# Exact attention over 3,136 keys: the order of a query tile's score pairs, weighted sums and maxima

## The chip, the core and the metric

The kernel runs on one core of a Trainium2 chip. A core has TensorE (PE: matrix products, results in PSUM; its weight loads, PEld, run beside it), VectorE (DVE), ScalarE (ACT), GpSimd (POOL, which works on SBUF alone here) and DMA queues. Each engine works through its own list of instructions in order and waits at semaphores for the others. PSUM has eight banks of 128 partitions by 512 floats. The metric is the device time of one execution in microseconds (us); 2514.32 us before (median of 3 runs, 2513.51 to 2514.39).

## The reference

Four 224x224 pictures become 56x56 = 3,136 tokens of 64 channels; a Swin tower of two blocks, then global attention with one head over all 3,136 tokens of a picture, then eight gated experts. The change touches the attention alone:

```
h = _layernorm(x, ln1_g, ln1_b)
q, k, v = jnp.split(h @ qkv_w + qkv_b, 3, axis=-1)
attn = jnp.einsum('bnc,bmc->bnm', q, k) + bias_table[rel_idx]
attn = jax.nn.softmax(attn, axis=-1) * scale
out = jnp.einsum('bnm,bmc->bnc', attn, v) @ proj_w + proj_b
```

The relative bias depends on the distance of key and query alone, clipped at 1,023; all keys beyond that distance on one side share one entry, which the softmax lets drop out.

## The kernel before

Attention is a loop over 28 query tiles `U` (4 images x 7 tiles of 448 queries, `UNITS`, `QT`, `HALF`). A tile meets its image's 25 tiles of 128 keys as 13 *pairs* `k` (pair 12 is one key tile, split by query). Scores stand keys down, queries across, so a pair fills two PSUM banks; three such pairs of banks turn round (`two_banks(place)`, `place % 3`), the other two banks are `X` (side work) and `O` (the outputs that the weighted sums build up). A *score item* is one pair's product. Each query tile has 18 of them, in the places 0 to 17 of `SCORE_ORDER`:

- `ahead(U + 1, k)`: all 13 pairs of the **next** tile, without its maxima, so that the maximum over all keys is known before the exponentials. DVE runs the maxima (`maxima`, L1403 to L1411). Pairs 0 to 7 are also *kept*: ACT copies them to SBUF (`keep_scores`, L1327 for the second key tile, L1329 for the first; DVE and ACT take the two banks crosswise).
- `again(U, k)`: pairs 8 to 12 of **this** tile a second time, now less the maxima (they have been added to the queries' constant row); ACT takes their exponentials straight out of PSUM (`exponentials`, L1339, L1341).

A place may only be filled when the item three places before has left its banks (`free_banks`, `held`). The kept pairs are lowered by the maxima on POOL in SBUF (L1314) and then their exponentials are taken on ACT (`stored_exponentials`, L1333). For each pair a *weighted sum* `weighted(U, k)` (L1232, L1235) multiplies the exponentials with the values into `O`.

The *maxima's chain* of a tile: the last maxima; `join_maxima` on DVE (L1418); `turn_maxima` on PE (four transposes, L1208); a reduction and a widening on DVE (L1424, L1427, `widen_maxima`); `spread_maxima` on PE (four transposes, L1216, into `X`); `take_spread` on DVE (a copy for POOL, L1432, and two one-partition additions to the queries, L1433 and L1434). Only then POOL can lower the kept pairs and `again` can start.

Side work through `X`: `query_side` (the queries of tile U + 2, L1193, taken by DVE in L1373) and, for the first tile of an image, `value_side` (the image's values in four parts, L1199, taken in L1378 and L1381). `evacuate` (L1441) reads `O` after a tile's last weighted sum. For a picture's query tiles 4, 5 and 6 DVE adds a bias in PSUM to 1, 5 and 8 of the first key tiles (`late_keys`, L1392) before maxima and copy.

The order on every engine is written out by hand, as three loops over `U` (PE, ACT, DVE) that must agree, and by the tables `AHEAD_ORDER`, `WEIGHTED_ORDER`, `SCORE_ORDER`, from which the waits are counted. Nothing schedules them.

Of the kernel before, what the change touches and what calls it, by code (L numbers as in the profile page):

```python
# [27 lines left out]
TP = 2 * HW  # L28
# [52 lines left out]
    "maxima_spread": "VectorE: minus its maxima, on every partition",  # L81
# [79 lines left out]
def build(nc, img, out, d):  # L161

    ctx = ExitStack()
    with ctx:
# [769 lines left out]
        with ExitStack() as part:  # L934
# [161 lines left out]
            AHEAD_ORDER = (0, 1, 8, 2, 3, 4, 9, 5, 6, 10, 7, 11, 12)  # L1096
            WEIGHTED_ORDER = (8, 9, 0, 1, 10, 2, 3, 4, 11, 5, 6, 7, 12)
            SCORE_ORDER = (0, 1, 8, -8, 2, -9, 3, 4, -10, 9, 5, 6, 10, 7, 11, 12, -11, -12)
# [39 lines left out]
            def value_parts(U):  # L1138

                return [(U // QT, i) for i in range(4)] if U and U % QT == 0 else []  # L1140

            def side(U, x):

                before = 8
                for V in range(U):
                    before += (V + 2 < UNITS) + len(value_parts(V)) + 2 * (V + 1 < UNITS)
                return before + (0, len(value_parts(U)), (U + 2 < UNITS) + len(value_parts(U)),
                                 (U + 2 < UNITS) + len(value_parts(U)) + 1)[x]

            SIDES = side(UNITS, 0)  # L1150

            with nc.Block() as block:
                @block.tensor
                def _(e):
# [22 lines left out]
                    def ahead(U, k, place):  # L1177
                        if U < UNITS:
                            free_banks(U - 1, place)
                            if k == 0:  # L1180
                                e.wait_ge(on["side_taken"].sem, on["side_taken"].at(side(U - 2, 1) + 1 if U > 1 else U + 1))
                            scores(U, k, place).then_inc(on["scored_ahead"].sem, 1)

                    def again(U, k, place):
                        free_banks(U, place)
                        if k == 8:
                            e.wait_ge(on["side_taken"].sem, on["side_taken"].at(side(U - 1, 3) + 1 if U else 8))
                        scores(U, k, place).then_inc(on["attn_scored"].sem, 1)
# [14 lines left out]
                    def turn_maxima(U):  # L1203
                        if U < UNITS:
                            e.wait_ge(on["side_taken"].sem, on["side_taken"].at(side(U - 1, 2) if U else 6))
# [5 lines left out]
                    def spread_maxima(U):  # L1211
                        if U < UNITS:
                            e.wait_ge(on["side_taken"].sem, on["side_taken"].at(side(U - 1, 3) if U else 7))
                            e.wait_ge(on["maxima_widened"].sem, on["maxima_widened"].at(U + 1))
                            for i in range(4):
                                last = e.transpose(X[:, TP * i:TP * (i + 1)], wide[:, i], ident[0:TP, 0:TP])  # L1216
                            last.then_inc(on["side_ready"].sem, 1)

                    def weighted(U, k):
                        b, n = U // QT, HALF // 2  # L1220
                        if k == 8:
                            e.wait_ge(on["attn_evacuated"].sem, on["attn_evacuated"].at(U))
                            e.wait_ge(on["side_taken"].sem, on["side_taken"].at(side(U, 1)))
# [18 lines left out]
                    ahead(0, 1, 1)  # L1242
                    ahead(0, 8, 2)
                    ahead(0, 2, 4)
                    for i in range(2):
                        value_side(0, i, i + 1, (X, O)[i])
                    ahead(0, 3, 6)
                    ahead(0, 4, 7)
                    ahead(0, 9, 9)
                    ahead(0, 5, 10)  # L1250
                    for i in range(2, 4):
                        value_side(0, i, i + 1, (X, O)[i % 2])
                    ahead(0, 6, 11)
                    ahead(0, 10, 12)
                    ahead(0, 7, 13)
                    ahead(0, 11, 14)
                    ahead(0, 12, 15)
                    turn_maxima(0)
                    spread_maxima(0)
                    for U in range(UNITS):  # L1260
                        ahead(U + 1, 0, 0)
                        for b, i in value_parts(U)[0:1]:
                            value_side(b, i, side(U, 0) + i, X)
                        ahead(U + 1, 1, 1)
                        for b, i in value_parts(U)[1:2]:
                            value_side(b, i, side(U, 0) + i, X)
                        ahead(U + 1, 8, 2)
                        for b, i in value_parts(U)[2:3]:
                            value_side(b, i, side(U, 0) + i, X)
                        again(U, 8, 3)  # L1270
                        ahead(U + 1, 2, 4)
                        for b, i in value_parts(U)[3:4]:
                            value_side(b, i, side(U, 0) + i, X)
                        again(U, 9, 5)
                        if U + 2 < UNITS:
                            query_side(U + 2, side(U, 1), X)
                        weighted(U, 8)
                        weighted(U, 9)
                        weighted(U, 0)
                        weighted(U, 1)  # L1280
                        ahead(U + 1, 3, 6)
                        ahead(U + 1, 4, 7)
                        again(U, 10, 8)
                        ahead(U + 1, 9, 9)
                        ahead(U + 1, 5, 10)
                        weighted(U, 10)
                        weighted(U, 2)
                        weighted(U, 3)
                        weighted(U, 4)
                        ahead(U + 1, 6, 11)  # L1290
                        ahead(U + 1, 10, 12)
                        ahead(U + 1, 7, 13)
                        ahead(U + 1, 11, 14)
                        ahead(U + 1, 12, 15)
                        again(U, 11, 16)
                        again(U, 12, 17)
# [21 lines left out]
                def _(e):  # L1318
# [16 lines left out]
                    def exponentials(U, k, place):  # L1335
                        e.wait_ge(on["attn_scored"].sem, on["attn_scored"].at(AGAIN * U + k - 7))
                        e.wait_ge(on["attn_weighted"].sem, on["attn_weighted"].at(PARTS * U + max(k - 10, 0)))
# [6 lines left out]
                    for k, place in ((0, 0), (1, 1), (2, 4), (3, 6), (4, 7), (5, 10), (6, 11), (7, 13)):  # L1344
                        keep_scores(0, k, place)
                    for U in range(UNITS):
                        keep_scores(U + 1, 0, 0)
                        keep_scores(U + 1, 1, 1)
                        exponentials(U, 8, 3)
                        keep_scores(U + 1, 2, 4)  # L1350
                        exponentials(U, 9, 5)
# [3 lines left out]
                        keep_scores(U + 1, 4, 7)  # L1355
                        exponentials(U, 10, 8)
                        stored_exponentials(U, 2)
                        keep_scores(U + 1, 5, 10)
                        stored_exponentials(U, 3)
                        stored_exponentials(U, 4)  # L1360
                        keep_scores(U + 1, 6, 11)
                        stored_exponentials(U, 5)
                        keep_scores(U + 1, 7, 13)
                        exponentials(U, 11, 16)
                        exponentials(U, 12, 17)
                        stored_exponentials(U, 6)
                        stored_exponentials(U, 7)

                @block.vector
                def _(e):  # L1370
# [42 lines left out]
                    def join_maxima(U):  # L1413
                        if U < UNITS:
                            e.wait_ge(on["maxima_running"].sem, on["maxima_running"].at(PARTS * (U + 1)))
                            if U:
                                e.wait_ge(on["side_ready"].sem, on["side_ready"].at(side(U - 2, 2) + 1 if U > 1 else 7))
                            e.tensor_tensor(joined[:], running[:, 0], running[:, 1], ALU.max).then_inc(on["maxima_joined"].sem, 1)  # L1418

                    def widen_maxima(U):  # L1420
                        if U < UNITS:
                            count = side(U - 1, 2) if U else 6
                            e.wait_ge(on["side_ready"].sem, on["side_ready"].at(count + 1))
                            e.tensor_reduce(out=least[:], in_=X[0:TP, :].rearrange("i (x k) -> i x k", x=4), axis=AX, op=ALU.max,  # L1424
                                            negate=True).then_inc(on["side_taken"].sem, 1)
                            e.wait_ge(on["side_taken"].sem, on["side_taken"].at(count + 1))
                            e.tensor_copy(wide, least[:].unsqueeze(2).broadcast_to([TP, 4, 128])).then_inc(on["maxima_widened"].sem, 1)  # L1427

                    def take_spread(U):
                        e.wait_ge(on["side_ready"].sem, on["side_ready"].at(side(U - 1, 3) + 1 if U else 8))  # L1430
                        e.wait_ge(on["stored_shifted"].sem, on["stored_shifted"].at(STORED * U))
                        e.tensor_copy(spread[:], X[:, 0:HALF]).then_inc(on["maxima_spread"].sem, 1)  # L1432
# [14 lines left out]
                    maxima(0, 1, 1)  # L1447
                    maxima(0, 8, 2)
                    maxima(0, 2, 4)
                    for i in range(2):  # L1450
                        take_values(0, i, i + 2, (X, O)[i])
                    maxima(0, 3, 6)
                    maxima(0, 4, 7)
                    maxima(0, 9, 9)
                    maxima(0, 5, 10)
                    for i in range(2, 4):
                        take_values(0, i, i + 2, (X, O)[i % 2])
                    maxima(0, 6, 11)
# [453 lines left out]
```

## Time and profile before

| | us |
|---|---|
| median of 3 runs | 2514.32 |
| the profiled execution, its own time | 2518.19 |
| its span, first to last instruction | 2516.3 |
| PE busy | 2066.5 (82%) |
| DVE busy | 1721.0 (68%) |
| ACT busy | 1391.7 (55%) |
| POOL busy | 1312.3 (52%) |

The attention lasts from about 1,180 to 2,140 us of the span. Busy time of PE includes the time that a product takes to run out of the array, and overlaps the next product, so it says little on how many more products would fit; the starts of the products say that. Granted clock is the share of TensorE's full speed of 2.4 GHz: 1.00, or 0.50 where it runs at 1.2 GHz.

### The profile page before, as it was taken

How to read it: one execution, taken by the hardware profiler on the slowest of the kernel's cores; microseconds unless marked ns; L12 is line 12 of the kernel's file. 1: busy time of each engine (PE TensorE's matmuls, PEld its weight loads, DVE VectorE, ACT ScalarE, POOL GpSimd, SP SyncE). 2: the span in 40 equal slices, each digit the busy share in tenths (PEclk: the TensorE clock that was granted, in tenths of full speed). 3: DMA queues.
4: the chain of work that ended last, by engine and by line, in shares of the span. 5: the costliest groups of instructions: out<-in, count | busy, mean ns of one | idle time of the engine just before them, and what ended most of it. 6: DMA issues, size and time to landing. Idle time of an engine off the chain costs nothing. (4 is left out here: it accounts for less than half of the span.)

```text
span 2516.3 us, 43939 instructions
## 1 busy us (share of the span) xinstructions
PE 2066.5 (82%) x15732; PEld 969.0 (39%) x15732; DVE 1721.0 (68%) x3431; ACT 1391.7 (55%) x2295; POOL 1312.3 (52%) x678
## 2 busy tenths in 40 slices
PE   3259999895599988775888888888888887799997
PEld 0035555443355544333333333233333332444443
DVE  4559999775699996666666555666565654587774
ACT  1146666564467664565554555555455555456564
POOL 4746666424566655224554444555534555266655
PEclk9999999897699997896998999899899989799999
DMA  1000000000000000002000000000000000000000
GB/s 25 4 0 1 0 0 0 3 1 5 1 1 0 0 0 1 4 13 51 1 1 0 1 1 1 1 1 1 1 1 1 1 1 1 14 8 12 12 8 16
DMA packets 8630, 12.07 MB, mean 5 GB/s; under 512 B 4072, under 2 KB 6173, under 8 KB 8253
## 3 DMA queue, kind: packets, MB, share of 16 engines
q1 hardware_dynamic: 8508, 10.48, 1.6%
q8 instruction: 73, 1.20, 0.2%
q14 instruction: 49, 0.39, 0.1%
HBM read 4.05 MB, written 3.21 MB: 3 GB/s over the span
## 5 line engine op out<-in xcount | busy, mean ns | idle before, releaser
L1314 POOL TENSOR_TENSOR store<-store,spread 128x896 f32<-128x896 f32 x224 | 458.7, 2082 | 481.3 <-DVE spread L1432 471.4
L547 POOL TENSOR_TENSOR kbd<-ksb,heads 64x3136 f32<-64x3136 f32 x70 | 387.6, 5537 | 221.9 <-ACT ksb L634 221.9
L1403 DVE TENSOR_TENSOR running<-bank,running 128x448 f32<-128x448 f32 x392 | 230.9, 621 | 205.5 <-PE bank L1169 188.1
L246 POOL TENSOR_TENSOR stat<-stat,neghalf 112x8 f32<-112x8 f32 x98 | 164.3, 1676 | 253.8 <-DVE stat L227 249.7
L1327 ACT COPY store<-bank 128x448 f32<-128x448 f32 x224 | 119.2, 532 | 302.6 <-PE bank L1169 293.6
L1169 PE MATMUL bank<-qp,kno 64*128 64x448 f32 x896 | 212.5, 588 | 46.1 <-ACT store L1329 31.1
L1169 PE MATMUL bank<-qp,kno_late 64*128 64x448 f32 x896 | 214.4, 593 | 43.7 <-ACT store L1329 28.0
L584 PE MATMUL bank<-kbd,qwin 113*64 113x392 f32 x1072 | 225.0, 525 | 1.5 <-DVE P L699 1.0
L1232 PE MATMUL bank<-store,vst 128*64 128x448 f32 x896 | 202.1, 560 | 17.0 <-ACT store L1333 17.0
L693 DVE TENSOR_REDUCE mx<-bank 128x8 f32<-128x392 f32 x268 | 150.0, 560 | 82.8 <-PE bank L584 82.4
L1333 ACT ACTIVATE store<-store 128x896 f32<-128x896 f32 x224 | 204.6, 957 | 2.1 <-POOL store L1314 2.1
L592 PE MATMUL bank<-ident,P 128*128 128x128 f32 x1024 | 155.3, 284 | 32.4 <-DVE P L710 32.3
L659 ACT ACTIVATE P<-P 128x392 f32<-128x392 f32 x265 | 143.8, 543 | 55.4 <-DVE P L699 55.4
L1329 ACT COPY store<-bank 128x448 f32<-128x448 f32 x224 | 119.9, 535 | 91.8 <-DVE running L1403 59.9
L1716 ACT ACTIVATE ehid<-bank,cols_sb 128x896 f32<-128x896 f32 x112 | 113.0, 1009 | 98.8 <-PE bank L1774 98.8
L258 PE MATMUL bank<-ident,normed 112*64 112x112 f32 x336 | 70.3, 390 | 116.4 <-DVE normed L233 105.9
L710 DVE TENSOR_TENSOR P<-P,bank 128x392 f32<-128x392 f32 x265 | 149.6, 564 | 9.1
L699 DVE TENSOR_TENSOR P<-bank,mx 128x392 f32<-128x392 f32 x268 | 149.0, 556 | 0.1
L592 PEld LDWEIGHTS bank<-ident,P 128*128 128x128 f32 x1024 | 109.1, 142 | 103.2 <-DVE P L710 75.3
L704 DVE TENSOR_REDUCE total<-P 128x8 f32<-128x392 f32 x265 | 145.8, 550 | 0.0
L663 ACT COPY pT<-bank 128x512 f32<-128x512 f32 x256 | 142.9, 584 | 3.5 <-PE bank L592 0.4
L1169 PEld LDWEIGHTS bank<-qp,kno 64*128 64x128 f32 x896 | 83.0, 193 | 155.4 <-DVE running L1403 71.2
(187 smaller groups left out, 3855.5 us busy)
## 6 DMA issues: line engine op xcount, KB each, us to landing
out<-xr SPq DMA_DIRECT2D x28, 112.0 KB
kno<-kno SPq DMA_DIRECT2D x2, 784.0 KB, 7.3
kno_late<-kno_late SPq DMA_DIRECT2D x2, 784.0 KB, 7.2
px<-in_x SPq DMA_DIRECT2D x4, 196.0 KB
ew<-in_ew SPq DMA_DIRECT2D x3, 256.0 KB, 3.7
biasT<-in_ext SPq DMA_DIRECT2D x1, 704.0 KB
qwin<-in_ident SPq DMA_DIRECT2D x32, 9.4 KB
w<-in_w SPq DMA_DIRECT2D x6, 64.0 KB, 2.1
```

The source lines that it names most:

```text
L246: e.tensor_tensor(stat[:, 1, :], stat[:, 2, :], neghalf[:], ALU.pow).then_inc(on["rstd_ready"].sem, 1)
L547: e.tensor_tensor(kbd[0:C, k], ksb[:, :, 0:WN].unsqueeze(2).broadcast_to([C, NW, NH, WN]), heads[:].unsqueeze(1).unsqueeze(3).broadcast_to ...
L584: last = e.matmul(S[g % 2][64 * a:64 * a + 64, 0:NH * WN], qwin[:, k, s], kbd[:, k, s].rearrange("c h t -> c (h t)"), start=True, stop=True)
L592: last = e.transpose(T[g % 2][:, 128 * hp:128 * hp + 128], P[:, 4 * k + g, 2 * hp:2 * hp + 2].rearrange("q h t -> q (h t)"), ident[:])
L693: e.tensor_reduce(out=mx[:, g % 2], in_=S[g % 2][:, 0:NH * WN].rearrange("q (h t) -> q h t", h=NH), axis=AX, op=ALU.max).then_inc(on["maxi ...
L699: e.tensor_tensor(P[:, 4 * k + g, :, 0:WN], S[g % 2][:, 0:NH * WN].rearrange("q (h t) -> q h t", h=NH), mx[:, g % 2].unsqueeze(2).broadcas ...
L710: e.tensor_tensor(P[:, 4 * k + g, :, 0:WN], P[:, 4 * k + g, :, 0:WN], inverse[:, g % 2].unsqueeze(2).broadcast_to([128, NH, WN]), ALU.mult ...
L1169: last = e.matmul(M[:, half, 0:HALF], keys(b)[at, 128 * (2 * k + half):128 * (2 * k + half + 1)], qp[at, U % 3], start=True, stop=True)
L1232: last = e.matmul(O[C * half:C * half + C, 0:HALF], vst[:, 2 * k + half], E[:, half], start=k == 8, stop=False)
L1314: e.tensor_tensor(kept(U, k), kept(U, k), spread[:].unsqueeze(1).broadcast_to([128, 2, HALF]), ALU.add).then_inc(on["stored_shifted"].sem, 1)
L1333: e.activation(kept(U, k), kept(U, k), ACT.Exp).then_inc(on["stored_exponentials"].sem, 1)
L1403: last = e.tensor_tensor(running[:, half], M[:, half, 0:HALF], running[:, half], ALU.max)
```

## The change

The same instructions on the same data, in another order on PE, ACT and DVE; one copy goes from DVE to ACT. What is different in a tile's round:

- The 18 score items stand in six groups of three. Behind the first stand the spreading of the maxima and the last two sums of the tile before; behind the others the sums of pair 8; 0 and 1; 2 and 3; 9, 4 and 5; 10, 6 and 11. Before, it was six items, the query product and four sums; five items and four sums; seven items and two sums; the turning; three sums; the spreading.
- The last two sums of a tile (pairs 7 and 12) are issued in the next round, behind its first three items.
- `spread_maxima` and what follows it stand in the next round too: DVE widens the maxima first, then takes items 0 and 8 of the next tile, then lowers the queries.
- The spread maxima are copied to SBUF by ACT (`spread_out`), behind its copies of item 0; DVE's `lower_queries` waits for that copy.
- The parts of a new image's values come in the order 2, 0, 1, 3, and only the sum that needs a part waits for it.

```
-            SCORE_ORDER = (0, 1, 8, -8, 2, -9, 3, 4, -10, 9, 5, 6, 10, 7, 11, 12, -11, -12)
+            SCORE_ORDER = (0, 8, 1, 2, -8, 9, 3, -9, 10, 4, -10, 5, 6, -11, 7, 11, -12, 12)
...
 (PE)
                     for U in range(UNITS):
                         ahead(U + 1, 0, 0)
...
+                        ahead(U + 1, 8, 1)
+                        ahead(U + 1, 1, 2)
+                        spread_maxima(U)
+                        if U:
+                            weighted(U - 1, 7)
+                            weighted(U - 1, 12)
+                        if new_image(U):
+                            value_side(U // QT, 2, side(U, "v2"), X)
+                        ahead(U + 1, 2, 3)
+                        again(U, 8, 4)
+                        ahead(U + 1, 9, 5)
+                        if new_image(U):
+                            value_side(U // QT, 0, side(U, "v0"), X)
+                        weighted(U, 8)
+                        ahead(U + 1, 3, 6)
+                        again(U, 9, 7)
+                        ahead(U + 1, 10, 8)
                         if U + 2 < UNITS:
+                            query_side(U + 2, side(U, "queries"), X)
                         weighted(U, 0)
                         weighted(U, 1)
...
+                        ahead(U + 1, 11, 15)
+                        again(U, 12, 16)
+                        ahead(U + 1, 12, 17)
+                        weighted(U, 10)
+                        weighted(U, 6)
                         weighted(U, 11)
-                        weighted(U, 5)
                         turn_maxima(U + 1)
-                        weighted(U, 6)
-                        weighted(U, 7)
-                        weighted(U, 12)
-                        spread_maxima(U + 1)
...
 (ACT)
+                    def spread_out(U):
+                        e.wait_ge(on["side_ready"].sem, on["side_ready"].at(side(U, "spread") + 1))
+                        e.wait_ge(on["stored_shifted"].sem, on["stored_shifted"].at(STORED * U))
+                        e.copy(spread[:], X[:, 0:HALF]).then_inc(on["maxima_spread"].sem, 1)
...
                         keep_scores(U + 1, 0, 0)
-                        keep_scores(U + 1, 1, 1)
-                        exponentials(U, 8, 3)
-                        keep_scores(U + 1, 2, 4)
+                        spread_out(U)
+                        keep_scores(U + 1, 1, 2)
+                        keep_scores(U + 1, 2, 3)
+                        exponentials(U, 8, 4)
...
 (DVE)
-                        take_spread(U)
+                        widen_maxima(U)
                         maxima(U + 1, 0, 0)
...
+                        maxima(U + 1, 8, 1)
+                        lower_queries(U)
+                        maxima(U + 1, 1, 2)
                         if U:
                             evacuate(U - 1)
```

On **PE**, round the end of a tile, before (`bank<-ident,joined` turns the maxima, `bank<-ident,normed` spreads them, `bank<-qp,kno` are score items, two such products each, `vst` products are weighted sums, `kno,score` the queries):

```order
L1232 MATMUL bank<-pexp,vst 64x448 x2
L1232 MATMUL bank<-store,vst 64x448 x2
L1208 MATMUL bank<-ident,joined 112x128 x4
L1232 MATMUL bank<-store,vst 64x448 x4
L1235 MATMUL bank<-pexp,vst 64x224 x2
L1216 MATMUL bank<-ident,normed 128x112 x4
L1169 MATMUL bank<-qp,kno 128x448 x12
L1193 MATMUL bank<-kno,score 128x448
```

and now:

```order
L1235 MATMUL bank<-pexp,vst 64x448 x2
L1235 MATMUL bank<-store,vst 64x448 x2
L1235 MATMUL bank<-pexp,vst 64x448 x2
L1209 MATMUL bank<-ident,joined 112x128 x4
L1170 MATMUL bank<-qp,kno 128x448 x6
L1216 MATMUL bank<-ident,normed 128x112 x4
L1235 MATMUL bank<-store,vst 64x448 x2
L1238 MATMUL bank<-pexp,vst 64x224 x2
L1170 MATMUL bank<-qp,kno 128x448 x6
L1235 MATMUL bank<-pexp,vst 64x448 x2
```

Three items (x6) now stand between turning and spreading, where two and a half sums stood; the last sums (pairs 7 and 12) follow the spreading, and the round's first run of six items with the query product is cut into two threes with those sums between.

On **DVE** at the same place before (`running<-bank` are maxima, `kno<-bank` is `evacuate`, `qp<-qp` lowers the queries):

```order
L1418 TENSOR_TENSOR joined<-running 128x448
L1424 TENSOR_REDUCE least<-bank 112x4
L1427 COPY normed<-least 112x512
L1432 COPY spread<-bank 128x448
L1433 TENSOR_TENSOR qp<-qp,bank 1x448
L1434 TENSOR_TENSOR qp<-qp,bank 1x448
L1405 COPY running<-bank 128x448 x2
L1441 COPY kno<-bank 128x56x8
L1403 TENSOR_TENSOR running<-bank,running 128x448 x2
L1408 TENSOR_TENSOR running<-bank,running 128x896
```

and now:

```order
L1431 TENSOR_TENSOR joined<-running 128x448
L1436 TENSOR_REDUCE least<-bank 112x4
L1439 COPY normed<-least 112x512
L1418 COPY running<-bank 128x448 x2
L1421 TENSOR_TENSOR running<-bank,running 128x896
L1443 TENSOR_TENSOR qp<-qp,bank 1x448
L1444 TENSOR_TENSOR qp<-qp,bank 1x448
L1416 TENSOR_TENSOR running<-bank,running 128x448 x2
L1451 COPY kno<-bank 128x56x8
L1416 TENSOR_TENSOR running<-bank,running 128x448 x2
```

The copy of the spread maxima is gone from DVE; items 0 and 8 come between widening and lowering, and item 1 and `evacuate` before item 2.

On **PE**, the middle of a tile's round before, from the query product on:

```order
L1193 MATMUL bank<-kno,score 128x448
L1232 MATMUL bank<-pexp,vst 64x448 x4
L1232 MATMUL bank<-store,vst 64x448 x4
L1169 MATMUL bank<-qp,kno 128x448 x10
L1232 MATMUL bank<-pexp,vst 64x448 x2
L1232 MATMUL bank<-store,vst 64x448 x6
L1169 MATMUL bank<-qp,kno 128x448 x8
```

and now:

```order
L1194 MATMUL bank<-kno,score 128x448
L1235 MATMUL bank<-store,vst 64x448 x4
L1170 MATMUL bank<-qp,kno 128x448 x6
L1235 MATMUL bank<-store,vst 64x448 x4
L1170 MATMUL bank<-qp,kno 128x448 x6
L1235 MATMUL bank<-pexp,vst 64x448 x2
L1235 MATMUL bank<-store,vst 64x448 x4
L1170 MATMUL bank<-qp,kno 128x448 x2
```

No run of items is longer than three, and two sums stand where four stood.

## Rows read from the trace of the kernel before

**Rows 1.** The page, part 5: group, busy, mean, idle before, releaser.

```profile
L1314 POOL TENSOR_TENSOR store<-store,spread 128x896 f32<-128x896 f32 x224 | 458.7, 2082 | 481.3 <-DVE spread L1432 471.4
...
L1403 DVE TENSOR_TENSOR running<-bank,running 128x448 f32<-128x448 f32 x392 | 230.9, 621 | 205.5 <-PE bank L1169 188.1
```

**Rows 2.** Timeline, POOL: start, us, engine, line, tiles, count, idle before, releaser.

```profile
1207.42 16.41 POOL L1314 TENSOR_TENSOR store<-store,spread 128x896 f32<-128x896 f32 x8 [9.88 <-issue]
...
1507.27 16.40 POOL L1314 TENSOR_TENSOR store<-store,spread 128x896 f32<-128x896 f32 x8 [14.88 <-DVE spread L1432]
...
1645.40 16.41 POOL L1314 TENSOR_TENSOR store<-store,spread 128x896 f32<-128x896 f32 x8 [22.48 <-DVE spread L1432]
...
2121.16 16.38 POOL L1314 TENSOR_TENSOR store<-store,spread 128x896 f32<-128x896 f32 x8 [20.18 <-DVE spread L1432]
```

**Rows 3.** Timeline of all engines through one tile without bias or new image.

```profile
1472.03 0.65 PE L1208 MATMUL bank<-ident,joined 128*112 128x128 f32 x4
...
1473.44 0.43 DVE L1427 COPY normed<-least 112x512 f32<-112x512 f32 x1
...
1474.64 0.60 PE L1216 MATMUL bank<-ident,normed 112*128 112x112 f32 x4
...
1475.17 2.53 PE L1169 MATMUL bank<-qp,kno 64*128 64x448 f32 x12
1475.28 0.62 DVE L1432 COPY spread<-bank 128x448 f32<-128x448 f32 x1 [1.42 <-PE bank L1216]
...
1476.24 0.53 ACT L1327 COPY store<-bank 128x448 f32<-128x448 f32 x1 [3.81 <-PE bank L1169]
...
1477.08 1.16 DVE L1405 COPY running<-bank 128x448 f32<-128x448 f32 x2
...
1478.80 1.16 DVE L1403 TENSOR_TENSOR running<-bank,running 128x448 f32<-128x448 f32 x2
1479.46 0.53 ACT L1329 COPY store<-bank 128x448 f32<-128x448 f32 x1 [0.75 <-DVE running L1403]
1479.89 0.93 ACT L1339 ACTIVATE pexp<-bank 128x896 f32<-128x896 f32 x1
1480.06 1.09 DVE L1408 TENSOR_TENSOR running<-bank,running 128x896 f32<-128x896 f32 x1
...
1482.06 0.91 PE L1193 MATMUL bank<-kno,score 64*128 64x448 f32 x2
...
1482.90 1.73 PE L1232 MATMUL bank<-pexp,vst 128*64 128x448 f32 x8
...
1486.06 3.43 PE L1169 MATMUL bank<-qp,kno 64*128 64x448 f32 x16
```

**Rows 4.** Timeline, near there: an item before a weighted sum; values.

```profile
1442.69 0.65 PE L1199 MATMUL bank<-ident,kno 64*128 64x64 f32 x7 [0.91 <-DVE qp L1434]
...
1458.46 1.02 PE L1169 MATMUL bank<-qp,kno 64*128 64x448 f32 x4 [0.25 <-ACT store L1329]
...
1459.41 0.20 PEld L1232 LDWEIGHTS bank<-pexp,vst 128*64 128x64 f32 x4 [0.65 <-ACT pexp L1339]
```

**Rows 5.** Timeline through a tile before which eight key tiles get a bias.

```profile
1607.68 1.16 DVE L1392 TENSOR_TENSOR bank<-bank,biasT 128x448 f32<-128x448 f32 x2
...
1617.75 3.25 PE L1232 MATMUL bank<-pexp,vst 128*64 128x448 f32 x8
```

**Rows 6.** Windows: engines' busy us (instructions), granted clock, DMA, GB/s.

```profile
1478.00:1512.00 34.00, 29.42 (x142) 11.13 (x142) 21.63 (x34) 20.50 (x33) 19.12 (x11) 1.00 0.00 1
...
1577.50:1578.00 0.50, 0.00 (x0) 0.00 (x0) 0.48 (x1) 0.50 (x2) 0.50 (x2) 0.68 0.00 0
...
1581.00:1581.50 0.50, 0.50 (x3) 0.19 (x1) 0.50 (x2) 0.11 (x1) 0.50 (x1) 0.91 0.00 0
...
1611.00:1612.00 1.00, 0.20 (x2) 0.00 (x0) 0.96 (x3) 0.53 (x1) 1.00 (x1) 0.91 0.00 0
...
1622.00:1623.00 1.00, 1.00 (x6) 0.14 (x2) 0.00 (x0) 0.00 (x0) 0.92 (x1) 0.97 0.00 0
```

More of the change, by code:

```diff
@@ L80 @@
     "maxima_widened": "VectorE: minus its maxima, by query, a row for each partition",
-    "maxima_spread": "VectorE: minus its maxima, on every partition",
+    "maxima_spread": "ScalarE: minus its maxima, on every partition",
     "first_running": "VectorE: the first tile of a kept pair is in the running maxima",
@@ L1136, in again_at, with new_image, sides, side @@
                 return pexp[:, {8: 0, 9: 1, 10: 2, 11: 0, 12: 1}[k]]
[L1138 to L1150, printed above, removed]
+            def new_image(U):
+                return U > 0 and U % QT == 0
+            def sides(U):
+                return (["spread"] + ["v2", "v0"] * new_image(U) + ["queries"] * (U + 2 < UNITS) + ["v1", "v3"] * new_image(U)
+                        + ["turn"] * (U + 1 < UNITS))
+            def side(U, name):
+                return 7 + sum(len(sides(V)) for V in range(U)) + sides(U).index(name)
+            SIDES = 7 + sum(len(sides(V)) for V in range(UNITS))
             with nc.Block() as block:
@@ L1211, in spread_maxima @@
                     def spread_maxima(U):
[L1212 to L1217, printed above, removed]
+                        e.wait_ge(on["side_taken"].sem, on["side_taken"].at(side(U, "spread")))
+                        e.wait_ge(on["maxima_widened"].sem, on["maxima_widened"].at(U + 1))
+                        for i in range(4):
+                            last = e.transpose(X[:, TP * i:TP * (i + 1)], wide[:, i], ident[0:TP, 0:TP])
+                        last.then_inc(on["side_ready"].sem, 1)
                     def weighted(U, k):
@@ L1282, in _ @@
[L1282 to L1286, printed above, removed]
+                        if new_image(U):
+                            value_side(U // QT, 1, side(U, "v1"), X)
+                        ahead(U + 1, 4, 9)
+                        again(U, 10, 10)
+                        ahead(U + 1, 5, 11)
                         weighted(U, 2)
                         weighted(U, 3)
-                        weighted(U, 4)
@@ L1290, in _ @@
[L1290 to L1296, printed above, removed]
+                        if new_image(U):
+                            value_side(U // QT, 3, side(U, "v3"), X)
+                        ahead(U + 1, 6, 12)
+                        again(U, 11, 13)
@@ L1301, in _ @@
[L1301 to L1303 removed]
+                    weighted(UNITS - 1, 7)
+                    weighted(UNITS - 1, 12)
                 @block.gpsimd
@@ new lines, in _ @@
+                        maxima(U + 1, 2, 3)
+                        if new_image(U):
+                            take_values(U // QT, 0, side(U, "v0"), X)
+                        maxima(U + 1, 9, 5)
+                        maxima(U + 1, 3, 6)
+                        if U + 2 < UNITS:
+                            take_queries(U + 2, side(U, "queries"), X)
+                        maxima(U + 1, 10, 8)
+                        if new_image(U):
+                            take_values(U // QT, 1, side(U, "v1"), X)
```

156 lines of the change are left out of this document (65 added, 91 removed).

## The prediction, made before the changed kernel ran

> **What bounds the kernel now.** I read the costliest groups of the page first, then POOL's timeline, then one tile's round on all engines, then the granted clock. The groups show that nobody is full: POOL sits idle longer than it works (481.3 against 458.7 us), waiting for the spread maxima, and DVE's largest group of maxima waits 188.1 us for PE's scores [rows 1]. So a round is a chain of waits across engines. POOL starts once per query tile and gives the length of a round: 16.4 of work and 14.88 of idle are 31.3 us where there is neither bias nor new image, 38.8 us in the tile whose row has 22.48 of idle [rows 2]. From its first start, 1207.42, to its last, 2121.16, there are 27 rounds, 913.7 us; this is the stretch that the change rearranges.
>
> What PE must do in a round I take from starts, since its busy time overlaps itself: three items with 2.53 us, the last one's 1.02 taken off, give 0.75 us an item [rows 3]; four weighted sums from 1482.90 to the next items at 1486.06 are 0.79 each, 0.84 for the queries before them [rows 3]; an item in front of a weighted sum takes 0.95, from 1458.46 to 1459.41, so 0.2 is lost at that switch [rows 4]; the spreading takes 0.53 [rows 3], the turning I put at 0.58 of its 0.65 in the same way. 16 full items and two of half the width (12.75), 12 sums and one half (9.9), queries, turning, spreading and a few switches come to some 25.5 us of 31.3. The other 6 us are waits for DVE, ACT and the maxima's chain.
>
> **The new round, step by step.** Nothing is removed; the same instructions run, and one copy goes from DVE to ACT. I follow the round from the start of the turning (0) to the next. First comes a stretch set by DVE, then one set by PE.
>
> *DVE's stretch, to the sum of pair 8.* The widened maxima are there 1.85 after the turning starts (1473.44 + 0.43 - 1472.03), and DVE is free then. One kept item costs DVE 1.18: from 1477.08 to 1480.06 lie two of them and one copy of 0.62 [rows 3]. Item 0 was issued at 0.58 and is visible 1.07 later (1475.17 to 1476.24), before DVE can start on it. So: item 0 to 3.05, item 8 (1.09 and a gap) to 4.15. PE meanwhile runs items 0, 8 and 1, and spreads at about 3.05; 0.64 later a copy can start (1474.64 to 1475.28); ACT's copy of this size takes 0.53, done at 4.25, about when DVE gets there. Lowering the queries (two additions: 1.80 from 1475.28 to 1477.08 less the copy's 0.6) ends at 5.5, item 1 at 6.7, `evacuate` (one more copy) at 7.3. Then half of item 2's maxima, 0.66 later ACT's crosswise copy, 0.43 later the exponentials of pair 8, 0.93 long and 0.1 for the signal: the sum of pair 8 starts at 9.4 [rows 3]. The sums of pairs 7 and 12, item 2, item 8 again and item 9 all fit on PE before that.
>
> *PE's stretch, from there to the next turning.* 11 sums x 0.79 = 8.7; ten full items and two half ones, 8.25; the queries 0.84; four switches of 0.2, 0.8. Together 18.6. Does anything wait in it? I carried DVE, ACT and POOL along at the durations above. The tightest places: item 7 needs item 5 out of its banks, 0.4 us ahead of need, because ACT's second copy of item 5 queues behind the exponentials of pair 4; the sum of pair 5 has 2 us in hand, the join of the maxima 0.6, POOL some 6. So 9.4 + 18.6 = 28.0 us against 31.3.
>
> *ACT's new copy* makes a wait on ACT: `spread_out` waits for PE's spreading, and behind it stand ACT's copies of item 1 and all later ones, and POOL. Item 1 is not wanted by DVE before 5.5, so nothing is late; POOL starts about 4.4 after the turning, on time for all sums. If that cover were gone, a copy of 0.53 a tile, 15 us in all, would be the price.
>
> *Bias.* An added bias is 0.6 (1.16 for two [rows 5]) in front of the maxima. For query tiles 4, 5 and 6 one, five and six of them stand in DVE's stretch (the other two of tile 6 belong to item 3, behind it, where DVE waits): 28.6, 31.0 and 31.6 us.
>
> *New image.* The transposes of one part take about 0.5 on PE (seven of eight: 0.65 with run-out [rows 4]). Part 2 must wait until the queries are lowered and pushes pair 8's sum back by 0.6; parts 1 and 3 and switches add 0.9: 29.5 us.
>
> *The clock.* After DVE's long stretches of bias it falls. In the microsecond from 1611 PE is busy for 0.20 while DVE does biases and maxima, and the granted clock falls in it from 1.00 (2.4 GHz) to 0.50 (1.2 GHz), to come back in the one from 1622 [rows 6]; two sums then take about twice their time, 3.25 for eight products against 1.73 [rows 3, 5]. Of these stretches the shortest I saw lasts from 1577.7 to 1581.05, 3.4 us, the longest 10.2 [rows 6]. At half speed PE loses half, 1.7 to 5.1 us, where it is the bound. The new round gives PE only two items between about 5.7 and 9.4, and the same two between 5.7 and 12.4 or 13.0 with bias. So I expect the fall in the eight rounds with five or six biases, and take 2.4 us each, near the short end since PE has no waits afterwards; 19 in all. For the other 19 rounds I take 6 together: a plain round of before stands at 1.00 throughout [rows 6], but it had PE a little busier in its gaps. The ends are 0 and 5.1 a round. The Trainium skill (page "TensorE: Matmul & The Clock Gate", section "HAM oscillation — how this bites in real kernels") says that a kernel whose bursts of matmuls are parted by waits drops back to the half clock and starts each burst cold; the bias rounds agree. [...]
>
> *Start.* The first spreading now stands behind three items, 2.2 us at full speed, 4.5 at half; the first tile's items use two of three bank pairs more than before, 0 to 1.5. I take 4. The last tile is bound by POOL as before: 0.
>
> **Sum.** 27 rounds: 12 plain x 28.0 = 336.0; 3 with a new image x 29.5 = 88.5; 4 x 28.6 = 114.4; 4 x 31.0 = 124.0; 4 x 31.6 = 126.4; together 789.3. Clock 25 and start 4: 818. Against 913.7 that is 95 less. The profiled execution took 2518.2 in its own time, so 2423 there; the median of the runs is 3.9 lower, hence 2419.
>
> **Rivals.**
>
> *A. The clock falls in nearly every round, for a short while.* For it: PE has two items in 3.7 us in front of pair 8's sum. Against: the plain rounds before had gaps too, and kept 1.00 [rows 6]. Price: 1.7 for each of 19 rounds instead of 6 together, +26, and up to 5.1 instead of 2.4 in the eight, +21: 2445 to 2466.
>
> *B. A wait that my walk misses.* ACT works through one list, with 19 of 28 us filled (17 copies that follow each other by 0.43, from 1479.46 to 1479.89, and twelve and a half exponentials of 0.93 [rows 3]), and item 5's margin is 0.4. If one kept item in each round is out of its banks 1.2 us late (one item's time on DVE), that is 27 x 1.2 = 32: 2451.
>
> *C. Slower.* The clock falls in every round in front of pair 8's sum and stays down as long as the longest row shows, 10.2 us, in the very stretch where PE is the bound: 27 x 5.1 = 138 instead of 25, so 2532. It decides against the change from 95 + 25 = 120 us of loss, 4.4 a round. For it: the change moves the waits of a round together into one gap. Against: after the gap PE has items and sums without a wait, and the shortest stretch came back after 3.4 us. [...]
>
> *D. The overlap does not come off.* DVE takes its list in order: if widening, lowering and the first maxima, now interleaved, delay each other by the 3.3 us that the round should win, nothing is left: about 2510. Against: the sum above counts every one of these instructions serially.
>
> **How the numbers follow.** Forecast 0.60, A 0.17, B 0.10, C 0.07, D 0.06. Range 2390 to 2475: the low end is the sum without any loss of clock (2394) and a little off the margins of 0.1 in the walk; the high end takes in A and B and some of both together. What a measurement of this kernel can tell from no change is about 0.2%, 5 us. Faster by more than that: forecast, A, B and part of D, 0.90; within it 0.03; slower 0.07.
>
> **What would show it.** POOL's idle between tiles should be 11.6 in plain rounds instead of 14.9, and its start 4.4 after the turning. In a plain round the first weighted sum after the queries are lowered (pair 8) should start 9.4 after the turning, with PE waiting about 1.9 for ACT's exponentials just before, and from there PE should have no wait longer than 0.3 until the next turning, 18.6 later. DVE's waits for score items should shrink from the 188.1 us of rows 1. The granted clock should fall in the biased rounds and hardly elsewhere. The forecast is wrong if PE waits for copies of items 3 to 7, if the first sum stands later than 10.5, or if the clock is down in plain rounds.

## The result and the profile after

| | before | after |
|---|---|---|
| median of runs (us) | 2514.36 | 2410.75 |
| lowest to highest | 2513.51 to 2518.69 | 2409.23 to 2413.52 |
| profiled execution (span) | 2518.19 (2516.3) | 2413.52 (2411.7) |

The ratio is 0.9586 (0.9569 to 0.9602). The forecast was 2419, with 2390 to 2475 as its range.

The rows of after stand here in the order of the prediction's list of signs. First the page's costliest groups, for POOL and for DVE's largest group of maxima:

```profile
L1319 POOL TENSOR_TENSOR store<-store,spread 128x896 f32<-128x896 f32 x224 | 459.2, 2087 | 376.2 <-ACT spread L1354 363.4
...
L1416 DVE TENSOR_TENSOR running<-bank,running 128x448 f32<-128x448 f32 x392 | 235.5, 622 | 137.8 <-PE bank L1170 85.0
```

POOL works as long as before and is idle for 105 us less (481.3 in [rows 1]), which is the whole gain of 104.6 in span. DVE waits 85.0 us for score items where it waited 188.1. The timeline of POOL gives the rounds: the first start, a plain round, one at the end of a round with eight biases, the last start:

```profile
1210.61 16.40 POOL L1319 TENSOR_TENSOR store<-store,spread 128x896 f32<-128x896 f32 x8 [12.88 <-issue]
...
1479.07 16.41 POOL L1319 TENSOR_TENSOR store<-store,spread 128x896 f32<-128x896 f32 x8 [11.68 <-ACT spread L1354]
...
1602.21 16.43 POOL L1319 TENSOR_TENSOR store<-store,spread 128x896 f32<-128x896 f32 x8 [17.00 <-ACT spread L1354]
...
2016.83 16.39 POOL L1319 TENSOR_TENSOR store<-store,spread 128x896 f32<-128x896 f32 x8 [15.17 <-ACT spread L1354]
```

Idle of 11.68 and 16.41 of work make 28.1 us a plain round, 31.3 before [rows 2]. The 27 rounds take 806.2 us against 913.7. Outside them nothing moved: 2411.7 less 806.2, and less the 3.2 by which the first start is later, is 1602.3; before it was 1602.6.

The same plain round on all engines, from one turning to the next, answers to [rows 3]:

```profile
1474.78 0.65 PE L1209 MATMUL bank<-ident,joined 128*112 128x128 f32 x4
...
1478.45 0.53 ACT L1354 COPY spread<-bank 128x448 f32<-128x448 f32 x1 [0.74 <-PE bank L1216]
...
1481.36 0.61 DVE L1451 COPY kno<-bank 128x448 f32<-128x448 f32 x1
...
1481.63 1.02 PE L1170 MATMUL bank<-qp,kno 64*128 64x448 f32 x4 [0.20 <-ACT store L1334]
1481.89 1.14 DVE L1416 TENSOR_TENSOR running<-bank,running 128x448 f32<-128x448 f32 x2
...
1484.04 0.97 PE L1235 MATMUL bank<-pexp,vst 128*64 128x448 f32 x4 [1.39 <-ACT pexp L1346]
...
1484.94 2.53 PE L1170 MATMUL bank<-qp,kno 64*128 64x448 f32 x12
...
1501.69 0.62 DVE L1431 TENSOR_TENSOR joined<-running 128x448 f32<-128x448 f32 x1
...
1502.88 0.65 PE L1209 MATMUL bank<-ident,joined 128*112 128x128 f32 x4
```

Pair 8's sum starts 9.26 after the turning, PE having waited 1.39 for its exponentials (1.9 was expected; item 9, at 1481.63, waited 0.20 for ACT's copy and kept PE busy to 7.87 after the turning). From there PE runs without a wait to the next turning, 18.84 later. The join of the maxima ends at 1502.31, 0.57 ahead of it.

PE's timeline in that round with eight biases (pair 8's sum, the items behind it, and the turnings at both ends), and windows (PE, weight loads, DVE, ACT, POOL busy with counts; then the granted clock) of the plain round and inside the biased one:

```profile
1564.20 0.65 PE L1209 MATMUL bank<-ident,joined 128*112 128x128 f32 x4
...
1576.82 1.76 PE L1235 MATMUL bank<-pexp,vst 128*64 128x448 f32 x4 [2.59 <-ACT pexp L1346]
1578.51 4.00 PE L1170 MATMUL bank<-qp,kno 64*128 64x448 f32 x12
...
1597.93 0.65 PE L1209 MATMUL bank<-ident,joined 128*112 128x128 f32 x4
```

```profile
1479.00:1507.00 28.00, 26.41 (x136) 10.71 (x134) 18.41 (x29) 18.68 (x31) 16.41 (x8) 1.00 0.00 1
...
1574.00:1575.00 1.00, 0.23 (x2) 0.00 (x0) 0.97 (x3) 0.53 (x1) 1.00 (x2) 0.84 0.02 8
1575.00:1576.00 1.00, 0.00 (x0) 0.00 (x0) 0.90 (x3) 0.68 (x2) 1.00 (x1) 0.50 0.00 0
...
1581.00:1582.00 1.00, 1.00 (x8) 0.47 (x5) 0.96 (x3) 0.53 (x1) 1.00 (x2) 0.74 0.00 0
```

The plain round stands at 1.00 (2.4 GHz) throughout. In the biased one PE stops, the clock falls to 0.50 (1.2 GHz) in the microsecond from 1574 and comes back in the one from 1581; pair 8's sum takes 1.76 instead of 0.97, three items 4.00 instead of 2.53. PE's stretch lasts 21.11, 2.27 more than in the plain round. Of the rounds behind the first, exactly the eight with five or eight biases fall.

### The profile page after: what moved, and what is told of

The parts are those of the page before. It is cut to its first block and busy times, and to the rows that moved or that the text cites. A ratio compares the mean times of both kernels' runs of the same rounds, so it can differ in the third digit from the quotient of the medians.

```text
span 2411.7 us, 43972 instructions
## 1 busy us (share of the span) xinstructions
PE 2020.0 (84%) x15732; PEld 971.5 (40%) x15732; DVE 1703.2 (71%) x3403; ACT 1399.3 (58%) x2323; POOL 1312.6 (54%) x678
## 5 line engine op out<-in xcount | busy, mean ns | idle before, releaser
L1332 ACT COPY store<-bank 128x448 f32<-128x448 f32 x224 | 121.3, 542 | 214.7 <-PE bank L1170 152.6
L1170 PE MATMUL bank<-qp,kno_late 64*128 64x448 f32 x896 | 204.8, 576 | 11.1 <-ACT store L1334 7.2
L1235 PE MATMUL bank<-store,vst 128*64 128x448 f32 x896 | 196.9, 549 | 1.0 <-ACT store L1338 0.8
L1334 ACT COPY store<-bank 128x448 f32<-128x448 f32 x224 | 122.8, 548 | 79.6 <-DVE running L1416 61.5
L1421 DVE TENSOR_TENSOR running<-bank,running 128x896 f32<-128x896 f32 x112 | 121.9, 1089 | 50.9 <-PE bank L1170 45.3
L1235 PE MATMUL bank<-pexp,vst 128*64 128x448 f32 x448 | 113.8, 586 | 43.0 <-ACT pexp L1346 40.6
```

The costliest lines, as they stand in the source:

```text
L1170: last = e.matmul(M[:, half, 0:HALF], keys(b)[at, 128 * (2 * k + half):128 * (2 * k + half + 1)], qp[at, U % 3], start=True, stop=True)
L1235: last = e.matmul(O[C * half:C * half + C, 0:HALF], vst[:, 2 * k + half], E[:, half], start=k == 8, stop=False)
```

## Experiments

All are edits of the changed kernel. Ratios are against the kernel before, run on the same chip beside them; the kernel after has 0.9586.

**1. chain_apart: the overlap taken out, the groups kept.** The maxima's chain and the last two sums stand ahead of the next tile's items again.

```
 (PE)
+    if U: weighted(U - 1, 7); weighted(U - 1, 12)
+    spread_maxima(U)
     ahead(U + 1, 0, 0); ahead(U + 1, 8, 1); ahead(U + 1, 1, 2)
-    spread_maxima(U)
-    if U: weighted(U - 1, 7); weighted(U - 1, 12)
 (ACT)
+    spread_out(U)
     keep_scores(U + 1, 0, 0)
-    spread_out(U)
 (DVE)
     widen_maxima(U)
+    lower_queries(U)
     maxima(U + 1, 0, 0); maxima(U + 1, 8, 1)
-    lower_queries(U)
```

> The groups of three stay; the last two sums (pairs 7 and 12), the spreading, the ACT copy and the lowering of the queries go back in front of the next tile's items 0, 8 and 1, so the maxima's chain no longer overlaps them. My theory (a round is DVE's stretch up to pair 8's sum, then PE's stretch): lowering ends 4.4 after the turning, then come items 0, 8, 1, evacuate and half of item 2 on DVE, so pair 8's sum starts at 10.6 instead of 9.3; a plain round 29.4 instead of 28.1, the whole 2447 us. Rival 1, the overlap is the whole gain: plain rounds back at 31.3, about 2497. Rival 2, the gain is all in the groups: 28.1, 2411.

Measured: 2455.33 (2451.66 to 2456.59), ratio 0.9753 (0.9737 to 0.9769). Two starts of POOL, the first behind a round in which the clock fell, the second behind one at 1.00, then PE's timeline in front of pair 8's sum and windows, both of the first:

```profile
1299.44 16.41 POOL L1319 TENSOR_TENSOR store<-store,spread 128x896 f32<-128x896 f32 x8 [14.72 <-ACT spread L1354]
...
1489.67 16.38 POOL L1319 TENSOR_TENSOR store<-store,spread 128x896 f32<-128x896 f32 x8 [13.07 <-ACT spread L1354]
```

```profile
1270.89 2.09 PE L1170 MATMUL bank<-qp,kno 64*128 64x448 f32 x8 [0.75 <-ACT store L1334]
1273.33 1.02 PE L1170 MATMUL bank<-qp,kno 64*128 64x448 f32 x4 [0.35 <-ACT store L1334]
1275.74 1.72 PE L1235 MATMUL bank<-pexp,vst 128*64 128x448 f32 x4 [1.39 <-ACT pexp L1346]
```

```profile
1274.00:1275.00 1.00, 0.35 (x2) 0.00 (x0) 0.90 (x3) 0.75 (x2) 1.00 (x2) 1.00 0.00 0
1275.00:1276.00 1.00, 0.26 (x2) 0.29 (x4) 0.94 (x1) 1.00 (x2) 1.00 (x1) 0.91 0.00 0
1276.00:1277.00 1.00, 1.00 (x4) 0.00 (x0) 0.00 (x0) 1.00 (x2) 1.00 (x2) 0.50 0.00 0
...
1279.00:1280.00 1.00, 1.00 (x8) 0.58 (x6) 0.69 (x2) 0.57 (x2) 1.00 (x1) 0.88 0.00 0
```

Seven of the eleven plain rounds behind the first take 29.47 us (29.4 expected). So the overlap brings 29.47 to 28.10, 1.4 of the 3.2 us, and by difference 1.8, from 31.3 to 29.47, are left to the groups with ACT's copy. One more takes 29.82, and three 31.1, because in them the clock falls just behind the start of pair 8's sum, PE having waited three times in front of it. This is rival A's mechanism, met in a plain round. Two of the three rounds with a new image fall as well (32.27 against 30.62). The five falls, 1.65 each, make the kernel some 8 us slower than expected: the overlap is also worth the falls that it keeps away.

**2. spread_dve: the copy of the spread maxima back on DVE.**

```
 (ACT)
-    spread_out(U)
 (DVE, in lower_queries)
+    e.wait_ge(side_ready, spread); e.wait_ge(stored_shifted, STORED * U)
+    e.tensor_copy(spread[:], X[:, 0:HALF]).then_inc(maxima_spread)
-    e.wait_ge(maxima_spread, U + 1)
     e.tensor_tensor(qp[0:1, ...
```

> The copy of the spread maxima goes back from ACT to DVE, in front of lowering the queries; all else as changed. My theory: it stands in DVE's stretch, minus 0.1 of slack there: 0.5 a round later, 28.6 plain, 2424 us in all. Rival, ACT's copy is worth nothing because DVE had time: 2411. Rival, ACT is the scarcer engine and gains by losing it: below 2405.

Measured: 2420.03 (2418.91 to 2421.74), ratio 0.9619 (0.9603 to 0.9635). Timeline of a round whose turning is at 1260.74:

```profile
1264.75 0.62 DVE L1443 COPY spread<-bank 128x448 f32<-128x448 f32 x1
...
1266.54 1.16 DVE L1415 TENSOR_TENSOR running<-bank,running 128x448 f32<-128x448 f32 x2
```

Item 1's maxima (the second row) start 5.80 after the turning, against 5.51 in after (1480.29 less 1474.78). From turning to turning ten of its eleven plain rounds behind the first take 28.40, 0.30 more, and one 28.77; the four with one bias take 29.07 against 28.53. So the copy on ACT is worth 0.3 in a plain round, where the prediction's price was 0.53, and 0.5 with one bias: DVE could copy at 4.01 and lowers the queries at 4.54, and with ACT's copy it lowers them at 4.24, having waited for it.

**3. sums_late: the two sums between groups five and six moved behind group six.**

```
-    weighted(U, 2); weighted(U, 3)
     ahead(U + 1, 6, 12); again(U, 11, 13); ahead(U + 1, 7, 14)
+    weighted(U, 2); weighted(U, 3)
```

> The sums of pairs 2 and 3 go behind the group of items 6, 11 again, 7, so two groups of three stand without sums between. My theory: PE then reaches item 7 before ACT and DVE have emptied the banks of item 5, and ACT's copies of items 6 and 7 wait for those sums' slots: 1.2 to 2.5 a round, 2443 to 2478 us. Rival, the sums between the groups only fill time and their place doesn't matter: 2411.

Measured: 2434.77 (2432.66 to 2439.8), ratio 0.9673 (0.9657 to 0.9689). Plain rounds take 29.04, so 0.94 more: the mechanism came, its size was expected too large. Timeline of such a round:

```profile
1499.60 1.02 PE L1170 MATMUL bank<-qp,kno 64*128 64x448 f32 x4 [0.87 <-DVE running L1416]
...
1501.63 0.53 ACT L1332 COPY store<-bank 128x448 f32<-128x448 f32 x1 [1.46 <-PE bank L1235]
```

PE's next item waits 0.87 for DVE to clear the banks, and ACT's copy waits 1.46 for a slot that the late sum frees. The second wait costs nothing: ACT and DVE catch up during the run of sums behind it. This pair of sums in its place between the two groups is worth 0.9 a round.

**4. repeats: products computed again to fill PE's gap in the biased rounds.** Item 8's second issue is run three times, and item 9 three or four times, into the same banks with the same values, in the rounds with five or eight biases alone. It leaves every result as it is.

```
-    scores(U, k, place).then_inc(attn_scored)
+    for _ in range(3 if k == 8 and late_keys((U + 1) % QT) > 4 else 1):
+        last = scores(U, k, place)
+    last.then_inc(attn_scored)
```

(and so for item 9)

> In the eight rounds with five or eight biases PE computes item 8 again three times and item 9 three or four times into the same banks, where it would wait for DVE; nothing else. My theory: the granted clock stays at 1.00 there and each of these rounds loses its 2 to 2.3 us of half clock: rounds of 30.4 to 31.2 instead of 32.6 to 33.8, 2393 to 2397 us in all. Rival, the clock costs nothing because DVE and ACT are the bound there: 2411. Rival, the added products delay the items behind them: above 2413.

Measured: 2394.2 (2388.08 to 2402.03), ratio 0.9518 (0.9492 to 0.9545). PE's timeline in a round with eight biases (the one of after that starts at 1564.20), and a window over nearly all rounds:

```profile
1559.76 5.70 PE L1170 MATMUL bank<-qp,kno 64*128 64x448 f32 x28 [0.72 <-DVE qp L1448]
1565.79 0.97 PE L1239 MATMUL bank<-pexp,vst 128*64 128x448 f32 x4 [0.33 <-ACT pexp L1350]
```

```profile
1230.00:1996.00 766.00, 726.53 (x3733) 304.36 (x3731) 520.08 (x800) 489.85 (x782) 427.02 (x208) 1.00 0.00 1
```

PE has 28 products (seven items) where two items stood with a wait of 1.40 between, waits 0.33 instead of 2.59 for the exponentials, and the sum again takes 0.97. The clock stays at 1.00, and pair 8's sum starts 12.62 after the turning as in after (1576.82 less 1564.20; here the turning is at 1553.17), so the added products delay nothing. Five biases now take 30.93, eight 31.10, the last round 29.27; plain rounds 28.11, as before. The eight rounds take 246.3 us instead of 263.2: the fall cost 16.9 us. More work on PE made the kernel faster, and the clock's part of the sum is measured by itself.

**5. Three further moves, one at a time.** evac_late puts `evacuate` behind item 2's maxima on DVE; w11_late moves the sum of pair 11 behind the next spreading, beside those of 7 and 12; w8_late moves pair 8's sum behind the third group and the queries.

```
 evac_late (DVE)
-    if U: evacuate(U - 1)
     maxima(U + 1, 2, 3)
+    if U: evacuate(U - 1)
 w11_late (PE)
+    if U: weighted(U - 1, 11)      (ahead of weighted(U - 1, 7))
...
-    weighted(U, 11)
     turn_maxima(U + 1)
 w8_late (PE)
-    weighted(U, 8)
     ahead(U + 1, 3, 6); again(U, 9, 7); ahead(U + 1, 10, 8)
     if U + 2 < UNITS: query_side(...)
+    weighted(U, 8)
     weighted(U, 0)
```

> Evacuate (the copy of the outputs of the tile before) goes behind item 2 on DVE, still ahead of pair 8's sum; nothing else. My theory, all of DVE's stretch counts: pair 8's sum 0.6 earlier after the turning, plain rounds 27.5 instead of 28.1, 2395 us. Rival, the stretch is set by ACT's copies and exponentials, not DVE: 2411.

> The sum of pair 11 goes from in front of the turning to behind the spreading, into DVE's stretch. My theory: PE's stretch is 0.8 shorter, but the turning then waits for the join of the maxima, which is 0.5 ahead of it now: 0.45 a round, 27.65 plain, 2399 us. Rival, PE's work in front of the turning was not the bound: 2411.

> The sum of pair 8 goes behind the third group (items 3, 9 again, 10) and the queries, to the sums 0 and 1. My theory: PE no longer waits for the exponentials of pair 8 with nothing to do; item 3 can start when item 2 has left its banks, 8.35 after the turning, and the items behind the queries come 1.0 earlier: 27.1 plain, 2382 us. Rival, the sum is wanted between the groups to give ACT and DVE time: item 9 again then waits for the same exponentials and nothing is won, 2411 or more.

| | measured | ratio | plain round |
|---|---|---|---|
| evac_late | 2393.4 (2391.65 to 2394.84) | 0.9508 (0.9493 to 0.9524) | 27.76 |
| w11_late | 2399.67 (2394.51 to 2402.9) | 0.9531 (0.9512 to 0.9551) | 27.66 |
| w8_late | 2377.02 (2373.99 to 2382.11) | 0.9448 (0.9429 to 0.9467) | 27.11 |

w11_late and w8_late came out as expected, to 0.01 a plain round. evac_late saves 0.34 where 0.6, `evacuate`'s whole time, was expected. The timeline of a round of evac_late, turning at 1465.21, shows why:

```profile
1470.72 2.40 DVE L1416 TENSOR_TENSOR running<-bank,running 128x448 f32<-128x448 f32 x4
...
1474.12 0.97 PE L1235 MATMUL bank<-pexp,vst 128*64 128x448 f32 x4 [1.04 <-ACT pexp L1346]
```

The four maxima of items 1 and 2 now take 2.40 in a row, so item 2's start about 1.2 behind item 1's; in after they start 1.60 behind (1480.29 to 1481.89), so only 0.4 was to be had. Pair 8's sum starts 8.91 after the turning, not 9.26. Its total was nevertheless lower than expected: 27 x 0.34 are 9.2 of the 17.4 us saved, and the eight rounds with five or eight biases are 6.9 shorter beyond that; one of them, 30.41 long, stays at 1.00. The row on which each of w11_late (PE's turning) and w8_late (PE's first item of the third group) now depends:

```profile
1467.65 0.62 PE L1209 MATMUL bank<-ident,joined 128*112 128x128 f32 x4 [0.26 <-DVE joined L1432]
```

```profile
1493.60 2.53 PE L1170 MATMUL bank<-qp,kno 64*128 64x448 f32 x12 [0.57 <-ACT store L1334]
```

The first is where a further sum moved would gain nothing: the join of the maxima ends last. The second shows that most of what is left of PE's gap is a wait for ACT's copies.

**6. three (all of 5 together) and four (three with the repeats of 4, item 8 three times, item 9 two or three).**

> The three moves together (evacuate behind item 2; pair 11's sum behind the spreading; pair 8's sum behind the third group and the queries). My theory: item 3 starts at 7.9 after the turning, the items behind the queries at 13.5 instead of 15.0, and 0.45 is won in front of the turning: 2.0 a round, 26.1 plain, 2356 us; the clock in biased rounds as before or better. Rival, the three take each other's gain because DVE's or ACT's own list becomes the bound: 2375 or more.

> The three moves, and in the eight rounds with five or eight biases item 8 again computed three times and item 9 two or three times, so that PE does not idle there. My theory: the granted clock falls in none of these rounds; of the kernel with the three moves alone four such rounds fell and took 30.6 to 30.8 instead of 29.0 to 29.1, so 5 to 8 us less, 2343 to 2346 us. Rival, the added products delay the items behind them by as much: 2350 or more.

Measured: three 2350.74 (2347.22 to 2355.18), ratio 0.9347 (0.9331 to 0.9363); four 2344.94 (2340.97 to 2348.31), ratio 0.9313 (0.9297 to 0.933). PE's timeline in a plain round of three, and POOL's start behind a biased round of four:

```profile
1427.93 5.02 PE L1170 MATMUL bank<-qp,kno 64*128 64x448 f32 x24
...
1448.68 0.62 PE L1209 MATMUL bank<-ident,joined 128*112 128x128 f32 x4 [0.26 <-DVE joined L1432]
```

```profile
1534.97 16.44 POOL L1324 TENSOR_TENSOR store<-store,spread 128x896 f32<-128x896 f32 x8 [12.54 <-ACT spread L1359]
```

In three a plain round takes 26.32. The single savings, 0.34, 0.44 and 0.99, make 28.10 less 1.77, or 26.33: they add up, since each is a different piece of the same chain. Six items follow each other without a wait where PE stood for pair 8. Four biased rounds of three are still 1.4 to 1.7 us longer than their likes in four (30.66 against the 28.96 of the last row, for five biases), because the clock falls in them. Both kernels beat before and after. Between three and four the totals decide little: the intervals of the ratio end at 0.9331 and 0.933, and the times overlap; only the rounds show the difference.

## Why the prediction was right

The terms of the sum, in us:

| term | predicted | measured |
|---|---|---|
| DVE's stretch, PE's stretch | 9.4, 18.6 | 9.26, 18.84 |
| 12 plain rounds | 336.0 | 339.8 (the first 2.5 over the others, 1.5 of it the clock) |
| 3 with a new image | 88.5 | 87.8 |
| 4 with one bias | 114.4 | 115.6 |
| 8 with five or eight, clock apart | 250.4 | 246.3 (from repeats) |
| clock in those eight | 19 | 16.9 |
| clock elsewhere | 6 | 1.5 (counted above) |
| first start | 4 | 3.2 (at half clock) |
| together | 818 | 809.4 |

*The two stretches.* Both lengths held within 0.25, and POOL's start came 4.29 after the turning (4.4). The errors, -0.14 and +0.24, have opposite signs, so that 28.0 came nearer to 28.10 than its parts; this is luck. The +0.24 is PE's way back from sums to items, which the walk put at nothing: a sum alone takes 0.90 to the next item (1484.04 to 1484.94), not 0.79, and over the eleven sums this makes 0.3. PE had no wait behind pair 8's sum, as the walk said, and item 5's margin of 0.4 held. So rival B (a missed wait) fell, and with a plain round 3.2 shorter so did D (no overlap); experiment 1 shows that the overlap by itself is worth 1.4, and experiment 2 that ACT's copy is worth 0.3. The rest, put down to the groups, is a difference; experiment 3 took one pair of sums out from between two groups and lost 0.9.

*Bias and new image.* A new image cost 1.15 over a plain round where 1.5 was put, one bias 0.79 where 0.6 was. These count from one start of POOL to the next, and POOL starts 4.65 after the turning, not 4.29, in rounds with five or eight biases, which puts 0.36 into the round before. From turning to turning, as the walk went, repeats (1493.70, 1522.24, 1553.17, 1584.64) has 28.54, 30.93 and 31.47 for one, five and eight biases, each within 0.15 of 28.6, 31.0 and 31.6.

*The first start.* The 4 came near only because the clock was down. PE's first turning and the three items in front of the first spreading, with the clock beside them, are in after

```profile
1203.41 1.07 PE L1209 MATMUL bank<-ident,joined 128*112 128x128 f32 x4 [1.90 <-DVE joined L1431]
1204.41 4.85 PE L1170 MATMUL bank<-qp,kno 64*128 64x448 f32 x12
```

```profile
1204.00:1205.00 1.00, 1.00 (x5) 0.57 (x5) 0.48 (x1) 0.00 (x0) 0.00 (x0) 0.50 0.00 0
```

and in repeats, whose order is the same up to there, at 1.00:

```profile
1203.84 0.62 PE L1213 MATMUL bank<-ident,joined 128*112 128x128 f32 x4 [1.90 <-DVE joined L1435]
1204.39 2.53 PE L1170 MATMUL bank<-qp,kno 64*128 64x448 f32 x12
...
1208.15 16.41 POOL L1323 TENSOR_TENSOR store<-store,spread 128x896 f32<-128x896 f32 x8 [9.99 <-issue]
...
1211.78 1.28 ACT L1350 ACT_TABLE_LOAD   x1
```

POOL starts 7.20 after the first turning in after and 4.31 after it in repeats, as in a plain round (4.29). So at full speed the three items cost next to nothing where the prediction put 2.2: PE runs them while DVE widens the maxima. The first round of repeats takes 29.11 at 1.00, 1.0 more than a plain one: ACT loads a table in front of the exponentials of pair 8. That of after takes 30.59; the 1.5 between them is the clock.

*The clock.* It fell where it was forecast to, in the eight biased rounds, and the price of 2.4 was 2.1. Rival A held in none of the eleven plain rounds behind the first, and C in none at all: the half clock lasted up to 7 us. That A was a real danger is shown by experiment 1, where PE's last wait is the same 1.39, behind two of 0.75 and 0.35 instead of one of 0.20, and three of eleven plain rounds fell. The Trainium skill (page "TensorE: Matmul & The Clock Gate", section "HAM oscillation — how this bites in real kernels") tells of a kernel whose bursts of matmuls are parted by waits for DMA, and each of whose bursts starts at the half clock; the biased rounds and experiment 4, where closing the gap takes the fall away, agree. It cannot be read as a rule for every round with a gap: the plain round of after, with PE waiting 1.39, stays at 1.00.

*What was wrong in size.* The total is 8.6 us too high. 2.3 of it is the last biased round: 29.27 (experiment 4) against 31.6, where the prediction put the last tile at 0. It lacks the query product, since there is no tile U + 2 (from turning to turning 30.72, not 31.47), and POOL starts 3.20 after the last turning, not 4.29, because the spreading has no items of a next tile in front of it and waits for DVE's widening alone, as these rows of repeats show:

```profile
1992.92 0.65 PE L1213 MATMUL bank<-ident,joined 128*112 128x128 f32 x4
1994.90 0.57 PE L1220 MATMUL bank<-ident,normed 112*128 112x112 f32 x4 [1.34 <-DVE normed L1443]
...
1996.12 16.39 POOL L1323 TENSOR_TENSOR store<-store,spread 128x896 f32<-128x896 f32 x8 [12.84 <-ACT spread L1358]
```

Another 1.5 is the three other rounds with eight biases (31.10 against 31.6 each). The rest is mostly clock: 2.1 in the eight rounds, and 4.5 of the 6 reserved for others, of which only the first round used any. Against these stand 2.3 more in the plain rounds and 1.2 more in those with one bias.

What stays open is why three plain rounds of experiment 1 fall and the others in the same order don't. Not tried was an order in which DVE takes fewer biases before pair 8's maxima, which would shorten the gap itself.

## What to carry to other kernels

The round of several engines was forecast here within 1% by following one tile serially through the engine that is late at each point, with start-to-start distances from the trace, and adding the stretches. When such a walk names the pieces of a chain, each is worth trying by itself: here three single moves added up to the hundredth of a us. Where the granted clock falls behind a gap, count its cost apart, and test it by filling the gap with products that nobody needs.

## What the hardware showed that was not expected

Filling PE's gap with repeated products was faster than leaving it empty, 2394.2 against 2410.75. The granted clock is not a function of the order alone: with one order, plain rounds of experiment 1 took 29.47 with the clock at 1.00 and 31.1 with a fall, and the first round, from turning to turning, took 33.50 in after with two falls and 29.14 in repeats with none. How long a fall lasts differs too: up to 7 us in after, while in experiment 1 the clock stood at half for at least nine microseconds of a biased round, with PE busy for 7.26 of them:

```profile
1334.00:1343.00 9.00, 7.26 (x18) 2.21 (x18) 5.90 (x10) 4.53 (x7) 9.00 (x5) 0.50 0.00 0
```
